# A scan block with its last states taken by chunk, gates in place, and the next block's first products brought forward

**Profiler page.** One profiled execution on the slowest core, in us unless ns is written; L12 is line 12 of the kernel. 1 busy time (PEld: TensorE's weight loads), 2 busy tenths in 40 slices (PEclk: granted clock), 3 DMA queues, 4 the chain that ended last, 5 costly groups with the idle time before them and its releaser, 6 DMA issues. The chain is left out here.

```text
span 371.1 us, 6059 instructions; the slowest of 8 cores (365.7 to 371.1 us)
## 1 busy us (share of the span) xinstructions
PE 302.3 (81%) x2433; PEld 173.6 (47%) x2433; DVE 205.0 (55%) x321; ACT 119.2 (32%) x258; POOL 88.6 (24%) x71
## 2 busy tenths in 40 slices
PE   1899997956975868787789899999989849779993
PEld 1764475632432523343367444444544414747562
DVE  5999965899998879999958221112211211110113
ACT  1101153799885656775303210000010000000012
POOL 1000022016699995666602000000000000000000
PEclk9999998955999989999999899999999987998998
DMA  7999601999995080300007999999999999999970
GB/s 185 294 328 230 129 2 45 306 319 340 349 340 213 0 256 2 127 0 0 2 0 224 301 364 317 343 335 341 347 343 348 339 345 333 333 325 343 344 250 24
DMA packets 12180, 86.89 MB, mean 234 GB/s; under 512 B 1596, under 2 KB 2348, under 8 KB 3640
## 3 DMA queue, kind: packets, MB, share of 16 engines
q1 hardware_dynamic: 11996, 86.39, 71.4%
q10 hardware_dynamic: 156, 0.11, 0.1%
HBM read 86.27 MB, written 0.22 MB: 233 GB/s over the span
## 5 line engine op out<-in xcount | busy, mean ns | idle before, releaser
L600 PE MATMUL psum<-flow,ident 128*128 128x432 f32 x128 | 57.8, 577 | 16.1 <-POOL flow L843 15.6
L843 POOL TENSOR_TENSOR flow<-flow,c_row 128x864 f32<-128x864 f32 x31 | 62.4, 2017 | 31.8 <-DVE flow L965 31.3
L965 DVE TENSOR_TENSOR_SCAN flow<-decay,psum 128x864 f32<-128x864 f32 x32 | 62.5, 1953 | 1.1
L1387 DVE TENSOR_TENSOR share<-psum,owner 128x288 f32<-128x288 f32 x16 | 7.3, 457 | 77.6 <-PE psum L1290 77.6
L1341 ACT ACTIVATE ys<-psum 128x192 f32<-128x192 f32 x16 | 5.3, 330 | 139.6 <-PE psum L1282 139.6
L763 ACT ACTIVATE decay<-dt,a_neg 128x280 f32<-128x280 f32 x96 | 43.5, 518 | 16.7 <-DVE flow L965 12.0
L600 PEld LDWEIGHTS psum<-flow,ident 128*128 128x128 f32 x128 | 23.4, 201 | 37.2 <-POOL flow L843 22.1
L951 DVE TENSOR_TENSOR psum<-dtu,psum 128x864 f32<-128x864 f32 x32 | 34.0, 1062 | 6.9 <-PE psum L580 4.3
L1236 PE MATMUL psum<-early_slots,xs 128*16 128x384 f32 x252 | 32.7, 506 | 0.6 <-PEq L1042 0.6
L1369 DVE COPY rows<-psum 128x384 f32<-128x384 f32 x16 | 8.9, 558 | 40.5 <-PE psum L1236 40.5
L1282 PE MATMUL psum<-early_slots,rows 128*32 128x192 f32 x504 | 27.5, 345 | 3.9 <-DMA early_slots<-in_experts 3.9
(11 more groups left out here) (218 smaller groups left out, 397.1 us busy)
## 6 DMA issues: line engine op xcount, KB each, us to landing
early_slots<-in_experts SPq DMA_DIRECT2D x42, 1152.0 KB, 30.0
late_slots<-in_experts SPq DMA_DIRECT2D x12, 1152.0 KB, 22.1
middle_slot<-in_experts SPq DMA_DIRECT2D x6, 1152.0 KB, 29.6
early_slots<-in_x_rest SPq DMA_DIRECT2D x3, 1512.0 KB, 19.7
w_slot<-in_experts SPq DMA_DIRECT2D x2, 1152.0 KB, 36.1
late_slots<-in_experts SPq DMA_DIRECT2D x2, 768.0 KB, 34.9
early_slots<-in_x_rest SPq DMA_DIRECT2D x2, 756.0 KB, 19.7
pack<-in_pack SPq DMA_DIRECT2D x1, 1201.5 KB
```

Source lines behind the costliest of these rows:

```text
L600: last = nc.tensor.matmul(bank(mem, Y_BANK[d] + a, HALF), mem.ident, half(mem.flow[u % FLOWS], a), start=n == 0, stop=n == NS - 1)
L843: nc.gpsimd.tensor_tensor(chunks(mem.flow[u % FLOWS]), chunks(mem.flow[u % FLOWS]), mem.c_row[u % C_ROWS].unsqueeze(1).broadcast_to([128, ...
L965: nc.vector.tensor_tensor_scan(tile[:, order], mem.decay[u % DECAYS][:, order], in_psum()[:, order], 0.0, ALU.mult, ALU.add).then_inc(scan ...
```

**Timings so far.**

| what | before |
| --- | --- |
| median of 3 runs | 373.76 us |
| the profiled execution: its time, its span on core 2 | 372.91 us, 371.1 us |
| spans of the 8 cores | 365.7 to 371.1 us |
| busy: PE, DVE, ACT, POOL | 302.3, 205.0, 119.2, 88.6 us |
| moved by DMA over the span | 86.89 MB, mean 234 GB/s |
| L965, the scans on DVE | 32 of 1.95 us |
| L951, the inputs on DVE | 32 of 1.06 us |
| L843, the products on POOL | 31 of 2.02 us |

**Reference program.**

```
h = tok(x)                                   # patches of 16 x 16, quantised: 64 images, 36 tokens, 192 wide
# attn: two Mamba directions of 384 channels and 16 states over the 36 tokens, forward and reversed
def _mamba(h, ...):
    u, z = jnp.split(h @ in_w.T, 2, axis=-1)
    u = silu(causal_conv(u) + conv_b)
    dt, Bm, Cm = jnp.split(u @ xproj_w.T, [DT_RANK, DT_RANK + D_STATE], axis=-1)
    dt = softplus(dt @ dt_w.T + dt_b)
    def step(hst, inp):
        dA = jnp.exp(dt_t[:, :, None] * A)
        hst = hst * dA + (dt_t * u_t)[:, :, None] * B_t[:, None, :]
        y = jnp.einsum('bdn,bn->bd', hst, C_t)
        return (hst, y)
    y = ys + u * D
    return (y * silu(z)) @ out_w.T
h = layernorm(h + x + concat(fwd_out, bwd_out) @ proj_w.T + proj_b)
# ffn: soft routing to 64 experts (768 hidden), weights w1 and w2 per expert
logits = einsum(l2norm(h), l2norm(phi))
d, c = softmax over the tokens, softmax over the experts
xs = einsum('bmd,bmn->bnd', xn, d)
y = einsum(einsum(gelu(xs @ w1 + b1), w2) + b2, c)
h = layernorm(h + y)
```

**Modification.**

1. The last three states of direction two (units 29 to 31) are taken chunk by chunk: unit 29 + c scans chunk c of all three states, with B and C rows of the three laid side by side. The y of chunk 0 is whole after unit 29, that of chunk 1 after unit 30.
2. The gate of each chunk follows its y; the gated values overwrite the gate (`gated` is `gate`, no longer `u`), the skip product overwrites `u`. The output products of direction one are all put between units.
3. Of the preparation of direction two, the adding of one and its subtraction go from POOL to ScalarE; other steps go to other units.
4. Half of a w2 (`FIRST_PART`) is loaded inside the scan block.
5. In the route block half of the masks go to ScalarE, the first up products and the rest of the laying out are made before the block is left.

```diff
+FIRST_PART = W2_COLS // 2
+HOLD_LAID = 3
-PE_LAZY = {3: (2,), 5: (3, 4), 6: (5,), 12: (6, 7), 13: (8,)}
+PE_LAZY = {3: (2,), 4: (3, 4), 5: (5,), 12: (6, 7), 13: (8,)}
+WHOLE_UNITS = 2 * NS - CH
+ROWS = [*range(27), 29, 27, 30, 28, 31]
+SHORT_RING = 24
+OUTPUT_UNITS = tuple(range(NS + 2, 2 * NS - 2)) + (NS + 4, NS + 7, NS + 10, NS + 12)
...
+        def flow(u):
+            return mem.flow[u % FLOWS if u < SHORT_RING else (u - SHORT_RING) % (FLOWS - 1)]
...
+                sp.wait_ge(y_added, NS + 6)
+                load_w2_part(sp, mem, w, EARLY + MIDDLE, slice(0, FIRST_PART), loaded)
...
+                def spread_last_b():
+                    pe.wait_ge(in_made, WHOLE_UNITS)
+                    pe.wait_ge(row_kept, len(ROWS))
+                    for k in range(CH):
+                        col = WHOLE_UNITS - NS + k
+                        for a in range(2):
+                            low, high = max(k * T, a * BANK), min((k + 1) * T, (a + 1) * BANK)
+                            if low < high:
+                                last = nc.tensor.matmul(last_rows()[:, low:high], mem.pick[:, col:col + 1].broadcast_to([SPLIT, 128]),
+                                                        mem.split[1][:, low - k * T:high - k * T], start=True, stop=True, skip_group_check=True)
+                    last.then_inc(b_made, 1)
...
+                def add_chunk(u):
+                    c = u - WHOLE_UNITS
+                    if u < UNITS - 1:
+                        pe.wait_ge(z_made, u + 1)
+                    else:
+                        pe.wait_ge(gated, 2 + c)
+                    for k in range(CH):
+                        if u == UNITS - 1:
+                            if k == 0:
+                                pe.wait_ge(third_z_made, 1)
+                            else:
+                                pe.wait_ge(last_z_made, k)
+                        for a in range(2):
+                            low, high = max(c * T, a * HALF), min((c + 1) * T, (a + 1) * HALF)
+                            if low < high:
+                                at = k * T - c * T
+                                last = nc.tensor.matmul(bank(mem, Y_BANK[1] + a, high - low, 128, low - a * HALF), mem.ident,
+                                                        flow(u)[:, at + low:at + high], start=False, stop=c == a + 1 and k == CH - 1, skip_group_check=True)
+                    last.then_inc(y_whole, 1)
...
-                    if NS + 1 < u < UNITS - 1:
-                        first_output(u - NS - 2)
-                add_y(UNITS - 1)
...
+                    for _ in range(OUTPUT_UNITS.count(u)):
+                        first_output(outputs)
+                        outputs += 1
+                for i in range(2):
                     out_product(1, 0, i)
+                add_chunk(UNITS - 2)
+                for i in range(2, NBLK):
+                    out_product(1, 0, i)
+                add_chunk(UNITS - 1)
+                for c in range(1, CH):
+                    for i in range(NBLK):
                         step = out_product(1, c, i)
...
+                def one_and_exp():                                   # ScalarE, unit 7
+                    act.wait_ge(exp_done, 2)
+                    nc.scalar.activation(t_one[1], t_exp[1], ACT.Identity, bias=1.0).then_inc(one_made, 1)
+                def exp_kept():                                      # ScalarE, unit 9
+                    act.wait_ge(one_made, 2)
+                    act.wait_ge(rest_made, 1)
+                    nc.scalar.activation(t_exp[1], t_one[1], ACT.Identity, bias=-1.0).then_inc(err_done, 1)
...
 POOL, between the units of direction one:
-    u == 5: xd subtract    u == 6: lower_parts(1)    u == 7: add one       u == 8: dt + exp
-    u == 9: subtract one   u == 10: dt - error       u == 12: dt + log     u == 13: dtu
+    u == 7: dt + exp       u == 9: dt - error        u == 11: dt + log
+    u == 12: xd subtract, lower_parts(1)             u == 13: dtu
+                pool.wait_ge(scanned, UNITS)
+                tile = chunk(flow(UNITS - 1), 0)
+                nc.gpsimd.tensor_tensor(tile, tile, chunk(mem.last_c, 0), ALU.mult).then_inc(third_z_made, 1)
...
 VectorE:
                 for u in range(UNITS):
                     state_in(u)
+                    if u == UNITS - 1:
+                        gate_chunk(0)
                     scan(u)
                     if u in (NS + 2, NS + 3):
-                        gate(0, u - NS - 2)
+                        gate(u - NS - 2)
+                gate_chunk(1)
                 ve.wait_ge(scanned, UNITS)
-                for c in range(CH):
-                    tile = chunk(mem.flow[(UNITS - 1) % FLOWS], c)
-                    nc.vector.tensor_tensor(tile, tile, mem.c_row[(UNITS - 1) % C_ROWS], ALU.mult).then_inc(last_z_made, 1)
-                for a in range(2):
-                    gate(1, a)
+                for k in range(1, CH):
+                    tile = chunk(flow(UNITS - 1), k)
+                    nc.vector.tensor_tensor(tile, tile, chunk(mem.last_c, k), ALU.mult).then_inc(last_z_made, 1)
+                gate_chunk(2)
                 row_stats(nc, mem, ve, out_psum, out_made, 1)
...
 route block, SyncE:
-                load_w2(sp, mem, w, EARLY + MIDDLE, loaded)
+                load_w2_part(sp, mem, w, EARLY + MIDDLE, slice(FIRST_PART, W2_COLS), loaded)
...
                 sp.wait_ge(xs_made, 1)
                 load_w2(sp, mem, w, SLOTS - 1, loaded)
+                freed_first_weights(nc, mem, sp, w, W1_SLOTS, loaded, begun)
...
 route block, TensorE, at its end:
+                hold_clock(nc, mem, 4, HOLD_LAID)
+                pe.wait_ge(begun.wide_laid, 1)
+                pe.wait_ge(begun.narrow_laid, 1)
+                up_products(nc, mem, pe, 0, loaded, begun)
```

More of the change, by code:

```diff
@@ L156, in load_w2, with load_w2_part @@
     engine.dma_start(mem.w2_slots[slot], w["experts"][pair][:, W1_COLS:]).then_inc(loaded.w2[slot], 16)
+def load_w2_part(engine, mem, w, pair, cols, loaded):
+    slot = pair % SLOTS
+    engine.dma_start(mem.w2_slots[slot][:, cols], w["experts"][pair][:, W1_COLS:][:, cols]).then_inc(loaded.w2[slot], 16)
 def load_pair(engine, mem, w, pair, loaded):
@@ L506, in images, with flow_before, row_at, last_rows @@
             return tile.rearrange("p (b t) -> p b t", t=M)
+        def flow(u):
+            return mem.flow[u % FLOWS if u < SHORT_RING else (u - SHORT_RING) % (FLOWS - 1)]
+        def flow_before(u):
+            return u - FLOWS if u < SHORT_RING + FLOWS - 1 else u - FLOWS + 1
+        def row_at(u):
+            return ROWS.index(u)
+        def last_rows():
+            return mem.psum[:, B_BANK * BANK:B_BANK * BANK + W]
+        def c_row(u):
+            return mem.c_row[u % C_ROWS] if u < WHOLE_UNITS else chunk(mem.last_c, u - WHOLE_UNITS)
         def half(tile, a):
@@ L794, in _ @@
                 for u in range(UNITS):
-                    keep_c(u)
+                    if u < WHOLE_UNITS and u != 2:
+                        keep_c(u)
+                    if WHOLE_UNITS - 3 <= u < WHOLE_UNITS:
+                        keep_c(u + 3)
                     if u + 2 < UNITS:
@@ L885, in _ @@
                         nc.gpsimd.tensor_tensor(mem.dt[1], mem.dt[1], t_log[1], ALU.add).then_inc(dt1_ready, 1)
+                    if u == 12:
+                        pool.wait_ge(high_kept, 2)
+                        pool.wait_ge(lazy_freed, lazy("xd", 1, 0) + 1)
+                        pool.wait_ge(z_made, u + 1)
+                        chain.settle(pool, nc.gpsimd.tensor_tensor(mem.xd[1][0:SPLIT], mem.xd[1][0:SPLIT], mem.split[1], ALU.subtract))
+                        lower_parts(1)
                     if u == 13:
@@ L961, in scan, with gate, gate_chunk @@
                         else:
-                            ve.wait_ge(y_added, u - FLOWS + 1 - d)
+                            ve.wait_ge(y_added, flow_before(u) + 1 - d)
                     order = slice(None, None, 1) if u < NS else slice(W - 1, None, -1)
-                    tile = mem.flow[u % FLOWS]
+                    tile = flow(u)
                     nc.vector.tensor_tensor_scan(tile[:, order], mem.decay[u % DECAYS][:, order], in_psum()[:, order], 0.0,
                                                  ALU.mult, ALU.add).then_inc(scanned, 1)
[L968 to L972, removed]
-                    else:
-                        ve.wait_ge(gate1_ready, 1)
-                    nc.vector.tensor_tensor(half(mem.gated[d], a), bank(mem, Y_BANK[d] + a, HALF), half(mem.gate[d], a), ALU.mult).then_inc(gated, 1)
+                def gate(a):
+                    ve.wait_ge(y_whole, a + 1)
+                    ve.wait_ge(lazy_freed, lazy("z", 0, CH - 1) + 1)
+                    nc.vector.tensor_tensor(half(mem.gated[0], a), bank(mem, Y_BANK[0] + a, HALF), half(mem.gate[0], a), ALU.mult).then_inc(gated, 1)
+                def gate_chunk(c):
+                    ve.wait_ge(y_whole, 2 + c + 1)
```

(51 more changed lines are left out.)

200 lines of the change are left out of this document (104 added, 96 removed).

**Effect.** New time over old: 0.9882, so faster.

The changed kernel takes 369.58 us (median of 4 runs, 367.69 to 372.63) against 373.9 us before (4 runs): ratio 0.9882, 95% interval 0.9837 to 0.9927, so it is 1.2% faster, 4.3 us. The interval puts the gain between 0.7 and 1.6%. The profiled execution took 367.69 us; the page is that of core 5, span 365.9 us. Medians of times leave out the executions in which one half of the chip was over 1% longer than the other at a lower clock.

What follows compares the result with a forecast made beforehand. VectorE was taken to bound the scan block, and the weight stream at 336 to 345 GB/s what follows. Terms 2.3 + 3.1 - 0.5 + 1.7 = 6.6 us took 373.76 to 367.2 us, 8 times in 10 between 364.3 and 370.6.

Steps and rivals of the forecast that it cites:

- the prediction's frame: Scan block and weight stream: what counts is how early the scan block ends and how many bytes are left then.
- Preparation of direction two: Scan block: ScalarE takes two 2.38 us steps from Pool; of 4.3 us waits about 2 stay; saves 2.3 us.
- The tail: Last scan to next block, 8.4 us: work done earlier by chunk leaves about 4.9 us; saves 3.1 us.
- The spreading of the last rows: End of scan block: spreading the last three rows between two scans may cost a wait of 0.5 us.
- The danger it named: Last eight units: flow ring, extra rows and doubled output products make TensorE late 1 to 1.5 us each; ends at 378 us.
- The stream: Weight stream behind the scan block: half a second weight (0.59 MB) loaded inside the block saves 1.7 us at 341 GB/s.

Runs made afterwards that it cites:

- the second series: Follow-up executions on another chip, kernel before beside them at 372.28 us; the changed kernel, nothing edited, took 369.87 us (2 executions).
- the changed kernel's second profile: Profile from running the changed kernel again with no edit: 369.87 us (2 executions), 0.9935 of the kernel before (of medians).

**Why the prediction was right, and where it was off.**

The prediction said 367.2 us from 373.76, a gain of 6.6; measured were 369.58 us, a gain of 4.3 us (between 2.7 and 6.1 by the interval), inside its range of 364.3 to 370.6. That the kernel would get faster by over 1% came true by a small margin: 1.2%, with 0.7 to 1.6% as the interval. The direction and the main mechanism held. That the number came out this near is partly luck, as two terms were too large and an effect that had no term made up for part of it.

**The main cause.** The kernel is faster because the scan block ends earlier, and the full weight stream behind it starts earlier: from the first state input to the start of the route block the median core took 113.8 us before (105.28 + 8.48) and 108.8 after (102.44 + 6.40), 4.9 us less. The stream that follows took 165.7 and 165.5 us for 54.5 and 53.9 MB in the two compared executions. On the mean core the whole span fell by 4.7 us. That the time to the start of the stream counts was the prediction's frame, and it held.

**Preparation of direction two, predicted 2.3 us: right.** The claim was that Pool's backlog held back TensorE and VectorE, and that a wait of about 2 us would stay. With the old preparation put back into the changed kernel, VectorE's long waits were 5.03 us instead of 2.96 and the scan part was 2.1 us longer. What stays is a wait of 0.7 us for Pool's last step and 1.65 us at the unit behind it (core 5), 2.2 us in one on most cores. Unforeseen were 0.44 and 0.24 us at units 6 and 7. They are gone with the old preparation; it also has the products for dt of direction two a unit later on TensorE, which may be why, but that was not tried by itself. Between the kernel before and the changed one the long waits fell by only 1.3 us, as the units got shorter and left Pool less room: in the changed kernel with only the old order of waits, and so the old unit length, they were 2.06 us, 2.2 below the 4.26 of before.

**The tail, predicted 3.1 us: the mechanism right, the size too large.** The time from the last scan to the route block fell from 8.48 to 6.40 us, and the gate put ahead of the last scan cost 0.24 us (the scan starts 0.28 us behind its input instead of 0.04), so 1.8 us net. The forecast left 4.9 us for what stays, without saying how they are made up. On core 5 they are 6.4: the last adds wait for the gate of the middle chunk and begin 1.1 us behind the scan, they take 1.7 us, the eight output products that still follow end 2.6 us behind them, and statistics and the change of block take the last 1.0. With the seven moved products put behind the last adds again, the tail was 8.76 us: it is these products, out of TensorE's chain, that made the tail shorter. The smaller gates and products on VectorE make room for them and brought nothing by themselves.

**The spreading of the last rows, predicted a loss of 0.5 us: none at the usual clock.** The first chunked unit's input starts 0.03 us behind the scan before it, on all eight cores of the first profiled execution. On two cores that were granted a clock of 0.81 there, in a later execution, the loss came: 0.69 us of waiting for TensorE.

**The danger it named, TensorE late in each of the last eight units: it did not come.** Behind the second unit of direction two no core of the first profiled execution shows a wait of VectorE over 0.15 us ahead of a state input.

**The stream, predicted 1.7 us for 0.59 MB: not visible in the compared executions, 1.4 us over all.** In the first pair the rate behind the 30th us was 335 GB/s after and 339 before, which gave back 1.5 us; why is not shown. With the half weight back in the route block the stream was 165.4 us against 163.3 of the changed kernel beside it, 2.1 us. Over all eight profiles with and without it the difference is 1.4 us, while the profiles with it scatter by 2.2 us among themselves. The changes inside the route block do not show: with them the stream took 165.4 us for 54.5 MB, without them 165.4 and 165.7.

**The step that was missing.** The prediction had no term for the order of two waits on VectorE, and counted only waits that the profile names. The gaps of 0.10 us behind 31 scans are 0.04 us since the wait for the engine's own scan comes first and the wait for TensorE's row last: 2.0 us in sum. Exchanging these two statements alone in the kernel before took its scan part from 105.28 to 104.16 us, and its time to 0.9947 of before (0.9921 to 0.9974). Part of the 2.0 us is lost again, since Pool, which sets the pace while it prepares, gains nothing: the small gaps fell by 1.75 us there, and the long waits grew from 4.26 to 4.86 us. With the old order put back into the changed kernel the scan part was 1.1 us longer, and only 0.4 against the changed kernel's execution beside it.

**The sum, and from a core's gain to the kernel's.** Step by step these measured 2.1 us (preparation), 1.8 (tail), 0 (last rows), 0.1 (stream, first pair) and 1.1 (order of the waits), 5.1 in all, where the mean core's scan part, tail and stream shrank by 4.9. Against the forecast of 6.6 the tail lacks 1.3 and the stream 1.6 us, and the missing step and the loss that did not come gave back 1.6. The metric takes the slowest of eight cores, though. In the profiled pair it fell by 5.2 us (372.91 to 367.69), more than the mean core; the other three executions of the changed kernel took 369.1 to 372.63 us, with a mean core of 364.6 instead of 363.5, and make the medians differ by only 4.3. In the second series the mean of the cores above a clock of 0.93 fell by 5.9 us (367.9 to 362.0) and the time by 2.4 (372.28 to 369.87, two executions): the slowest core stood 4.8 us above the mean core, and 2.6 in the kernel before. In the first four executions no core's mean clock was below 0.94, so a lower clock is not the reason there. Why single executions and cores scatter this much stays open.

**What to carry to other kernels.**

When a full transfer queue starts at the end of a block, what shortens the way to that start can count in full: here the median core reached the start 4.9 us sooner and the mean core's span fell by 4.7 us, while the changes behind the start did not show; so cut the time to the start, and look for the bytes that can go ahead of it. Look also at the gaps that no wait accounts for: a constant 0.10 us behind each of 31 scans was worth 1.1 us of the scan part, more than half of what the redesigned tail gave, and the cure was the order of two statements. And in a tail cut into chunks, price what the in-order engine still has to do behind the last chunk, not the chunks.

**What the runs showed of the hardware.**

**The order of two waits ahead of one instruction.** Waiting last for a semaphore that VectorE's own preceding instruction raises left 0.10 to 0.11 us between the two; waiting for it first, and last for one that TensorE had raised long before, left 0.04 us. It showed in every profile: the kernel before and the changed kernel with the old order have the long gap, the others the short one. The traces show where the time goes. The wait written last becomes an instruction of its own on VectorE's sequencer, and the one written first is carried by the state input itself. The separate instruction, before (core 2, ahead of the input at 152.15) and after (core 5, ahead of the input at 151.07), as count, ns and start:

```profile
L949 DVEq EVENT_SEMAPHORE  x1: 21/21/21, 152.1 to 152.1; - x1
```

```profile
L1048 DVEq EVENT_SEMAPHORE  x1: 21/21/21, 149.5 to 149.5; - x1
```

Before, it waits for the scan: it starts 0.039 us behind the scan's end, takes 0.021, and the input starts 0.045 us behind it, 0.104 in all. After, it waits for TensorE's row and is through at 149.5, while the scan still runs to 151.03; then the input, which itself waits for the scan, starts 0.034 us behind it. These are the medians of some 200 inputs on the eight cores of each profile. In the changed kernel's second profile a few inputs whose row of B came just behind the scan had up to 0.107 us in the new order too. The Trainium skill, "Perfetto Trace Analysis", section "Identifying Dependency Chains", says that an instruction that waits for several engines may have separate wait instructions ahead of it. The traces agree: here it is one of 0.021 us, and what it costs depends on which of the two waits it carries.

**The first microseconds of a stream can be quicker than its later share.** Cores 0 and 1 of the kernel before; each core's times count from its own start, and the traces do not tell how the two stand to each other:

```profile
194.80:196.80 2.00, 1.86 (x19) 1.47 (x17) 1.96 (x7) 0.66 (x2) 1.09 (x1) 1.00 0.98 415
...
225.00:260.00 35.00, 32.59 (x417) 17.01 (x416) 6.82 (x28) 3.02 (x10) 0.00 (x0) 1.00 1.01 343
```

```profile
194.80:196.80 2.00, 1.97 (x21) 1.82 (x20) 1.93 (x7) 0.00 (x0) 1.75 (x3) 1.00 0.55 170
196.80:198.80 2.00, 1.78 (x12) 0.91 (x10) 1.53 (x4) 1.85 (x3) 0.00 (x0) 1.00 1.05 350
225.00:260.00 35.00, 32.85 (x423) 16.94 (x415) 7.07 (x29) 2.51 (x9) 0.00 (x0) 1.00 1.00 341
```

Core 0 moves 415 GB/s in its first full window, core 1 only 350, and both have 343 and 341 later. The Trainium skill, "DMA: Bandwidth & Descriptors", section "Bandwidth", gives each of two neighbouring cores about half of their memory's bandwidth, roughly 358 GB/s, when both stream; the 335 to 343 GB/s of the steady stream here stand a little below it. The 415 stand above it, as they would if the neighbour was not streaming yet, but no trace here can show that it was not.

**A lower granted clock on a pair of cores.** In the changed kernel's second profile cores 6 and 7 had a mean granted clock of 0.888 and 0.886, the six others 0.949 to 0.961. The tail on core 6, and on core 5:

```profile
182.82:190.54 7.72, 6.75 (x33) 5.22 (x33) 2.90 (x8) 0.00 (x0) 0.83 (x2) 0.81 0.00 0
```

```profile
181.23:187.64 6.41, 5.45 (x31) 4.20 (x30) 2.90 (x9) 0.00 (x0) 0.82 (x2) 1.00 0.00 0
```

At 0.81 the tail took 7.72 us instead of 6.4, with VectorE busy 2.90 us in both. The scan part was longer too, 104.1 us against a median of 103.1, though each scan took 1.94 us on both: it is VectorE's long waits that grew, from 3.66 to 4.5 us. Cores granted such a clock were about 4.8 us longer than the others in the changed kernel (4 cores of 2 executions), and 2.2 and 3.0 us longer in the kernel before in its two series. The longer tail alone does not explain this difference: with the seven output products put behind the last adds the tail grew by even more at that clock, from 8.76 to 10.29 us, and those cores were only 2.7 us longer.
